# L0 self attention of a two-layer decoder: the softmax row sums made by products with a tile of ones

**Profile.** One profiled execution on the slowest core, in us unless ns is written; L12 is line 12 of the kernel. 1 busy time (PEld: TensorE's weight loads), 2 busy tenths in 40 slices (PEclk: granted clock), 3 DMA queues, 4 the chain that ended last, 5 costly groups with the idle time before them and its releaser, 6 DMA issues.

```text
span 471.1 us, 8592 instructions; the slowest of 8 cores (470.4 to 471.1 us)
## 1 busy us (share of the span) xinstructions
PE 459.1 (97%) x3020; PEld 386.0 (82%) x3020; DVE 251.8 (53%) x578; ACT 289.8 (62%) x815; POOL 301.4 (64%) x288
## 2 busy tenths in 40 slices
PE   8999999999999999999999999999999999999995
PEld 6877557687777767699999899998869999999973
DVE  3777463555664576714645444454444455444544
ACT  5799416656656662536887767677704676666821
POOL 2177753666665946643998787887840586696861
PEclk9999999999999999999999999999999999999998
DMA  7978549546434363000298424224250376530000
GB/s 206 326 235 224 199 127 314 184 122 236 130 146 161 126 212 120 1 1 1 70 283 291 163 91 159 109 101 169 89 179 1 119 259 205 199 113 2 1 0 22
DMA packets 12377, 67.14 MB, mean 143 GB/s; under 512 B 2224, under 2 KB 2736, under 8 KB 4784
## 3 DMA queue, kind: packets, MB, share of 16 engines
q1 hardware_dynamic: 12336, 66.60, 42.9%
HBM read 66.34 MB, written 0.26 MB: 141 GB/s over the span
## 4 chain that ended last, share of the span: by engine, by line
PE 84%; ACT 4%; DVE 4%; issue 3%; POOL 2%; DMA 2%; SPq 0%; POOLq 0%; ACTq 0%; DVEq 0%
PE bank L55 51%; PE bank L2113 5%; PE bank L1000 3%; PE bank L992 3%; PE bank L2135 2%; PE bank L910 2%; PE bank L1035 2%; DMA w_raw<-in_a_wq 2%; PE bank L319 2%; PE bank L325 1%; PE bank L320 1%; PE bank L755 1%; ACT a_pb L585 1%; PE bank L1822 1%; PE bank L1811 1%
## 5 line engine op out<-in xcount | busy, mean ns | idle before, releaser
L180 POOL TENSOR_TENSOR w_low<-w_raw,w_high 128x512 fp32r<-128x512 f32 x158 | 202.0, 1298 | 56.9 <-ACT w_high L166 52.3
L166 ACT ACTIVATE w_high<-w_raw 128x512 fp32r<-128x512 f32 x148 | 84.6, 631 | 1.2 <-DMA w_raw<-in_a_wq 1.2
L55 PE MATMUL bank<-xT_high,w_high 128*128 128x256 f32 (+1 forms) x176 | 50.5, 287 | 0.4 <-DVE w_low L183 0.2
L55 PE MATMUL bank<-xT_high,w_low 128*128 128x256 f32 (+1 forms) x176 | 49.9, 284 | 0.0
L55 PE MATMUL bank<-xT_low,w_high 128*128 128x256 f32 (+1 forms) x176 | 49.9, 284 | 0.0
L1657 POOL TENSOR_TENSOR a_pb<-a_pb,a_rinv 128x512 f32<-128x512 f32 (+1 forms) x32 | 25.8, 827 | 32.5 <-DVE a_rinv L1776 32.5
L1709 ACT ACTIVATE a_pb<-bank,a_nmax 128x256 f32<-128x256 f32 x64 | 26.4, 417 | 13.5 <-DVE a_nmax L1768 12.2
L55 PEld LDWEIGHTS bank<-xT_high,w_high 128*128 128x128 f32 x176 | 33.1, 188 | 1.1 <-DVE w_low L183 0.5
L55 PEld LDWEIGHTS bank<-xT_low,w_high 128*128 128x128 f32 x176 | 33.1, 188 | 0.1
L55 PEld LDWEIGHTS bank<-xT_high,w_low 128*128 128x128 f32 x176 | 33.1, 188 | 0.0
L2113 PE MATMUL bank<-x_xT,w_raw 128*128 128x128 f32 x256 | 31.0, 275 | 0.0
(11 more groups left out here) (303 smaller groups left out, 1278.3 us busy)
## 6 DMA issues: line engine op xcount, KB each, us to landing
w_raw<-in_x_wq SPq DMA_DIRECT2D x16, 1024.0 KB, 6.1
w_raw<-in_x_wo SPq DMA_DIRECT2D x16, 1024.0 KB, 6.3
w_raw<-in_a_wo SPq DMA_DIRECT2D x9, 1024.0 KB, 9.8
w_raw<-in_a_wq SPq DMA_DIRECT2D x8, 1024.0 KB, 7.7
w_raw<-in_x_wk SPq DMA_DIRECT2D x3, 1024.0 KB, 18.0
w_raw<-in_x_wv SPq DMA_DIRECT2D x3, 1024.0 KB, 9.9
w_raw<-in_f_w SPq DMA_DIRECT2D x2, 1024.0 KB, 6.2
w_raw<-in_a_wk SPq DMA_DIRECT2D x1, 1024.0 KB, 5.8
```

Of the source, the lines that this page charges most:

```text
L55: last = nc.tensor.matmul(out, lhsT, rhs, start=start and i == 0, stop=stop and i == len(passes) - 1, skip_group_check=cover)
L166: self.nc.scalar.activation(self.high[:, slot, c], raw, ACT.Copy).then_inc(self.m.high_act, 1)
L180: self.nc.gpsimd.tensor_tensor(self.low[:, slot, c], raw, f32(self.high[:, slot, c]), ALU.subtract).then_inc(self.m.low_pool, 1)
```

**Old kernel.**

| what | before |
|---|---|
| median time (3 runs) | 473.8 us (472.99 to 474.17) |
| the profiled execution: time / span of the slowest core | 473.22 us / 471.1 us |
| spans of the 8 cores | 470.4 to 471.1 us |
| granted TensorE clock, by core | 0.996 to 1.000 |
| TensorE matmul busy, share of the span | 97% |
| ScalarE / VectorE / GpSimd busy | 62% / 53% / 64% |

**Reference program.**

```python
scores = jnp.einsum('bqhd,bkd->bhqk', q, k1) / jnp.sqrt(jnp.float32(HD))
scores = jnp.where(causal, scores, -jnp.inf)
weights = jax.nn.softmax(scores, axis=-1)
attn = jnp.einsum('bhqk,bkd->bqhd', weights, v1)
return attn.reshape(b, t, H * HD) @ wo_w.T + wo_b
```

**Patch.** The exponentials lose their accumulators. A tile `ones` [128, 2, 32] is made once by GpSimd; it has ones in the columns of the even or the odd head of a strip and zeros in the others. `attend` follows each four products with the values by four with the ones, from the same turned probabilities, into columns 128 to 255 of the same bank, so that each output element has its row sum beside it. VectorE then takes the reciprocal of 128x128 sums out of PSUM and multiplies. The small reciprocals on VectorE, `spread` on GpSimd, `turn_sums` on TensorE and the copy of its result on ScalarE go.

```diff
 def gpsimd(pool):
-        for t in (kd, pick_h, pick_l, vd):
+        for t in (kd, pick_h, pick_l, vd, ones):
             last = nc.gpsimd.memset(f32(t[:]), 0.0)
         last.then_inc(m.zeroed, 1)
+        pool.wait_ge(m.zeroed, 1)
+        for odd in range(2):
+            last = nc.gpsimd.memset(ones[:, odd, odd * HD0:(odd + 1) * HD0], 1.0)
+        last.then_inc(m.ones_made, 1)
...
-        def spread(c, qt):
-            pool.wait_ge(m.inv_done, outputs(c, qt))
-            if c:
-                pool.wait_ge(m.rt_ready, outputs(c - 1, qt))
-            heads_of = rinv[:, qt].rearrange("p (o s) -> p s o", o=2).unsqueeze(3)
-            nc.gpsimd.tensor_copy(rexp[:, qt].rearrange("p (s o d) -> p s o d", o=2, d=HD0),
-                                  heads_of.to_broadcast([P, STRIPS, 2, HD0])).then_inc(m.spread, 1)
...
 def scalar(act):
                     last = nc.scalar.activation(pv[:, i], SB[u % 3][:, i * wd:(i + 1) * wd], ACT.Exp,
-                                                bias=nmax[:, u % PBUF, i:i + 1],
-                                                accum_out=rsum[:, c % 2, qt, j + i:j + i + 1])
+                                                bias=nmax[:, u % PBUF, i:i + 1])
...
-            if u >= 7 and (u - 7) % UN in (0, 4):
-                c, qt = (u - 7) // UN, (u - 7) % UN // 4
-                act.wait_ge(m.rt_ready, outputs(c, qt))
-                nc.scalar.activation(rt[:, qt], sums_turned(qt), ACT.Copy).then_inc(m.rt_out, 1)
...
 def output(dve, c, qt):
-        dve.wait_ge(m.rt_out, outputs(c, qt))
+        dve.wait_ge(m.o_ready, 3 * c + 1 + 2 * qt)
+        nc.vector.reciprocal(rt[:, qt], sums_of(qt)).then_inc(m.inv_done, 1)
+        dve.wait_ge(m.inv_done, outputs(c, qt))
         nc.vector.tensor_tensor(of[:, qt], OB[qt][:, 0:P], rt[:, qt], ALU.mult).then_inc(m.of_done, 1)
...
 def vector(dve):
-            if u >= 2 and (u - 2) % UN in (1, UN - 1) and u - 2 < UB:
-                c, qt = (u - 2) // UN, (u - 2) % UN // 4
-                dve.wait_ge(m.exp_done, u - 1)
-                nc.vector.reciprocal(rinv[:, qt], rsum[:, c % 2, qt]).then_inc(m.inv_done, 1)
...
 def attend(b):
             for half in range(2):
-                for strip in range(STRIPS):
...
-                    last = nc.tensor.matmul(OB[qt][strip * STRIP:(strip + 1) * STRIP, 0:P], vd[:, kt, odd],
-                                            pt[:, unit % TBUF, at], start=odd == 0 and kt == 0,
-                                            stop=odd == 1 and half == 1, skip_group_check=True)
+                for left, at in ((vd, 0), (ones, P)):
+                    for strip in range(STRIPS):
...
+                        weights = vd[:, kt, odd] if left is vd else ones[:, odd]
+                        last = nc.tensor.matmul(OB[qt][strip * STRIP:(strip + 1) * STRIP, at:at + P], weights,
+                                                pt[:, unit % TBUF, head], start=odd == 0 and kt == 0 and left is vd,
+                                                stop=odd == 1 and half == 1, skip_group_check=True)
             last.then_inc(m.o_ready, 1)
-
-        def turn_sums(c, qt):
-            pe.wait_ge(m.spread, outputs(c, qt))
-            nc.tensor.transpose(sums_turned(qt), rexp[:, qt], k.ident[:]).then_inc(m.rt_ready, 1)
...
-            if u >= 6 and (u - 6) % UN in (0, 4):
-                turn_sums((u - 6) // UN, (u - 6) % UN // 4)
...
-                if u == UB + 3:
-                    turn_sums(NCH - 1, 1)
```

More of the change, by code:

```diff
@@ L383, in l0_self_attention @@
     qs = sb("qs", [P, 2, PAIR, S], R)
-    nmax, rsum = sb("nmax", [P, PBUF, 4]), sb("rsum", [P, 2, NT, HPC])
-    rinv = sb("rinv", [P, NT, HPC])
-    rexp, rt, of = (sb(n, [P, NT, P]) for n in ("rexp", "rt", "of"))
+    nmax = sb("nmax", [P, PBUF, 4])
+    ones = sb("ones", [P, 2, STRIP])
+    rt, of = (sb(n, [P, NT, P]) for n in ("rt", "of"))
     pb = sb("pb", [P, PBUF, 4, P])
@@ L397, in l0_self_attention @@
     bias_kv, scale_kv, sign_k, low_k = (cols[:, NCH + i:NCH + i + 1] for i in range(4))
-    m = semaphores(k, "a0", "cst cst2 kv_in x_in0 x_in1 kv_hi kv_lo x_hi x_lo kv_made kv_done kf_hi kd_done "
+    m = semaphores(k, "a0", "ones_made cst cst2 kv_in x_in0 x_in1 kv_hi kv_lo x_hi x_lo kv_made kv_done kf_hi kd_done "
                    "vt_ready vd_out cst_split zeroed picks q_ready q_hi q_lo st_ready st_act st_dve s_ready "
-                   "max_done exp_done inv_done spread rt_ready rt_out t_ready out_act out_dve o_ready of_done o_hi o_lo o_hi_last o_lo_last "
+                   "max_done exp_done inv_done t_ready out_act out_dve o_ready of_done o_hi o_lo o_hi_last o_lo_last "
                    "y_ready bias_done")
@@ L410, in outputs, with sums_of @@
         return NT * c + qt + 1
-    def sums_turned(qt):
+    def sums_of(qt):
         return OB[qt][:, P:2 * P]
@@ L490, in gpsimd @@
             last = c == NCH - 1
-            spread(c, 0)
             split(3 * c)
@@ L500, in gpsimd @@
                 split(3 * c + 1)
-            spread(c, 1)
             if not last:
@@ L763, in attend @@
                 pe.wait_ge(m.vd_out, 1)
+                pe.wait_ge(m.ones_made, 1)
             if b == 1:
@@ L769, in attend @@
             for half in range(2):
-                for strip in range(STRIPS):
[L771 to L774, removed]
-                    last = nc.tensor.matmul(OB[qt][strip * STRIP:(strip + 1) * STRIP, 0:P], vd[:, kt, odd],
-                                            pt[:, unit % TBUF, at], start=odd == 0 and kt == 0,
-                                            stop=odd == 1 and half == 1, skip_group_check=True)
+                for left, at in ((vd, 0), (ones, P)):
+                    for strip in range(STRIPS):
+                        if part == 0:
+                            odd, kt, unit, head = half, 0, 2 * b + half, strip
+                        else:
+                            odd, kt, unit, head = part - 1, half, 2 * b + strip // 2, strip % 2 * 2 + half
+                        weights = vd[:, kt, odd] if left is vd else ones[:, odd]
+                        last = nc.tensor.matmul(OB[qt][strip * STRIP:(strip + 1) * STRIP, at:at + P], weights,
+                                                pt[:, unit % TBUF, head], start=odd == 0 and kt == 0 and left is vd,
+                                                stop=odd == 1 and half == 1, skip_group_check=True)
             last.then_inc(m.o_ready, 1)
-        def turn_sums(c, qt):
-            pe.wait_ge(m.spread, outputs(c, qt))
-            nc.tensor.transpose(sums_turned(qt), rexp[:, qt], k.ident[:]).then_inc(m.rt_ready, 1)
         for u in range(3):
```

**Outcome.** Slower: a run takes 1.8% more time than it did.

The changed kernel took 482.27 us (median; 481.59 to 483.86) against 473.99 us for the kernel before on the same chip: ratio 1.0181, 95% interval 1.0156 to 1.0206, so 8.3 us or 1.8% slower.

A forecast was written before the change was run, and what follows sets the result against it. TensorE was taken as the bound, with ScalarE also full from 24 to 48 us. Net +3.9 us of TensorE work against 3 to 4.5 us of idle time given back made about nothing: 474.2 us, range 471.3 to 477.0.

The forecast's parts named there:

- The added work, 4.8 us, less 0.9 us of transposes: On TensorE: twelve attends get weight loads of 0.4 us more each, 4.8 us; eight transposes go, 0.9 us; net +3.9 us.
- A quicker ScalarE gives back 3 to 4.5 us: TensorE's idle time before scores' weight loads, transposes, stacks and attends: a quicker ScalarE returns 3 to 4.5 us of it.
- VectorE has room for eight 128x128 reciprocals: VectorE, busy 9.60 of 12 us, swaps small reciprocals for eight of 128x128 and has room, though not much; no time added.
- Only TensorE's work and its waits on other engines count: Inside the stage only TensorE's own work and idle time count, as TensorE is full there; what comes later inherits them.
- slower rival: TensorE's idle time is fixed issue time and VectorE's maxima; only added products count, +3.5 to 477.3 us; slower had 0.32.

**Why the prediction missed.**

The forecast was no measurable change, 474.2 us with a range of 471.3 to 477.0; the change made the kernel 1.8% slower (ratio 1.0181, 1.0156 to 1.0206), 482.3 us.

The main cause of the measured outcome is the added products with the ones. Put alone into the kernel before, they made it 6.2 us slower (ratio 1.0132, 1.0080 to 1.0184; 7.4 us by the medians), about three quarters of the loss. They cost in two ways: as TensorE's own work, and because TensorE's instructions run out. Three ratios to the kernel before split the loss another way: 1.0181 for the changed kernel, 1.0114 for the same kernel with the loads of weights and constants held back during the exponentials, and 1.0067 for that one with plain copies in place of the reciprocals. Times 473 us, the loss of 8.6 us is 3.2 us of late instructions, 2.2 us of reciprocals, and 3.2 us of products less what ScalarE and the eight transposes gave back. By the intervals of the ratios each of these three terms is known to about 1 us.

- *The added work, 4.8 us, less 0.9 us of transposes.* Right in mechanism and near in size as TensorE's own work: the weight loads of an attend span 0.81 us instead of 0.38, so 12 x 0.43 = 5.2 us. What it costs in time is less: with the products alone, the cores without a hole ended 3.8 us later, not 5.2.
- *A quicker ScalarE gives back 3 to 4.5 us.* This is the step that failed first. It read the idle time before the weight loads as idle time of TensorE. The weight loads overlap running matmuls: before the change TensorE's own waits between 18 and 80 us were three of 0.3 us, and with ScalarE relieved the weight loads before the scores still stood idle 3.2 us of 3.7. The accumulators taken away alone made the kernel 1.1 us faster (0.9975, 0.9953 to 0.9998), and the cores without a hole 1.4 us. The relief was mis-sized too: it was put at 0.15 us for each exponential, and ScalarE's busy time fell by 4.3 us in all (289.8 to 285.5 us), 0.07 for each of 64. With 1.1 in place of 3 to 4.5, the same sum gives 5.2 - 0.9 - 1.1 = 3.2 us, about what is left when the two other costs are out (3.2 us by the ratio, 3.7 by the medians of the cores' spans). That agreement is partly luck: the products alone cost the cores without a hole 1.4 us less than 5.2, as if they filled the same slack that a quicker ScalarE gives back, and no run tells how the two act together.
- *VectorE has room for eight 128x128 reciprocals.* They were put at nothing. One takes 948 ns, and a copy of the same shape 280 ns. VectorE's busy share was not the matter but its order: an attend waited 1.4 us for a product behind one reciprocal, and the output projection 1.36 us for the low part of the outputs (what is left when the high part is taken off) behind two. With the loads held back, copies in their place took 2.2 us off: the second wait went, and the first shrank to 0.8 us. Part of the second wait looks like a clash, though no run isolates it: the 128x128 subtraction that makes the low part took 1.37 us while GpSimd's subtraction of 1.26 us ran, 0.70 us at the same place with the copies, and 0.29 us on the next tile.
- *Only TensorE's work and its waits on other engines count.* The prediction had no term for the supply of instructions, and its slower rival (477.3 us) hadn't either. That rival is also mis-added: it takes 3.5 us for the added products, where the prediction's own figures give 4.8, or 3.9 less the transposes (477.7), and either way it lies above the range's end of 477.0. With twice the products in each attend, a stretch of 257 records of TensorE's queues is used up in about 8.3 us instead of 11, and when the instructions that follow it are queued behind loads TensorE stands still for 0.6 to 3.6 us; in the profiled execution each core has such a hole, and the kernel's time is that of the unluckiest. All eight stand at one of two places of the program, and end 1.3 to 1.6 us after an instruction transfer. With the loads kept out of the stage (and no weights late for it) no hole over 0.5 us is left, the cores end within 0.8 us instead of 6.0, and the median falls from 482.3 to 478.4 us. Another order of loads, with the mixtures' constants late, gained the kernel before nothing (1.0002); the order that helped the changed kernel was not tried there.
- *The slowest core, added up.* Core 5 ended 11.5 us later than the same core before. With the loads held back that core, with the same two waits on VectorE and no hole, ended at 476.3 us, 5.8 us later than before. Its hole took 3.6 us. Behind the hole the granted clock was 0.68, 0.50, 0.50 and 0.62 in the four us from 41 to 45, which is at most 1.7 us more. That makes 11.1.

The Trainium skill, "Runtime: NRT & Kernel Launch", section "Instruction fetch mechanics", says that a sequencer fetches blocks of 16 KiB by its own DMA queue while it runs the current one, and calls the cost of crossing a block "mostly hidden". The transfers in these traces are of 16,384 bytes, as it says; hidden they are in most of the span, but not where the loads fill the DMA engines, with some 3.2 us of the median at stake.

The Trainium skill, "VectorE: DVE Perf Modes", section "First, the fixed hardware budget", describes the reciprocal as an iterative divide with a repeat count of 8. No run here shows the count. What the traces show is a time that grows with the columns: 192 ns for 8 columns out of SBUF and 948 ns for 128 out of PSUM, by the two an estimated 6.3 ns a column, where a copy of 128 columns takes 280 ns in all.

What stays open is why one core's transfer begins at 33 us and the next core's at 38. With no load in flight a transfer began 2.2 to 3.3 us after TensorE passed one of the places where the holes stand, and with loads running about 4 to 10 us after, so most of the delay looks like queueing behind the loads. No record here shows when a transfer was asked for, so this isn't shown directly.

**What to carry to other kernels.**

Before work is moved to the engine that sets the end, look at that engine's own waits, not at the idle time of its weight loads: here the waits summed to 0.9 us, and relieving ScalarE was worth 1.1 us. Many short products add work and instructions, and where loads keep the DMA engines full the instructions can come late; the signature is a hole ended by issue between two instructions that wait for nothing, always at the same few places of the program but on some cores and not on others, with a spread of the cores' spans. A full-width reciprocal on VectorE cost three copies here: invert before the sums are spread over columns, as the kernel before did (192 ns), and keep it out of the order in front of what TensorE waits for.

**What the runs showed of the hardware.**

- A transfer of the instruction queue moves 16,384 bytes, mostly in 0.9 to 1.5 us. Each of the 19 holes over 0.5 us that are ended by issue, between 18 and 80 us in the traces of all ten kernels, ended 1.3 to 1.6 us after such a transfer had ended. In the changed kernel they stand after 699 or 956 records of TensorE's queues.
- Behind a hole of 3.6 us the granted clock fell from 1.00 to 0.50, but only once TensorE was at work again. In the changed kernel's profile it fell behind the holes of 1.6, 2.8, 3.1 and 3.6 us and not behind those of 0.6 to 1.3 us; with the mixtures' constants late, a hole of 3.0 us brought no fall. Stretches of core 5 of the changed kernel (us from and to and length, busy us of TensorE, its weight loads, VectorE, ScalarE and GpSimd, then granted clock, DMA share, GB/s):

```profile
39.00:40.00 1.00, 0.00 (x0) 0.00 (x0) 0.00 (x0) 0.00 (x0) 0.49 (x1) 1.00 0.75 230
...
41.00:42.00 1.00, 0.81 (x15) 0.50 (x14) 0.00 (x0) 0.00 (x0) 0.00 (x0) 0.68 1.02 193
42.00:43.00 1.00, 1.00 (x6) 0.73 (x4) 0.00 (x0) 0.00 (x0) 0.00 (x0) 0.50 1.26 187
43.00:44.00 1.00, 1.00 (x7) 1.00 (x6) 0.86 (x2) 0.01 (x1) 0.00 (x0) 0.50 1.03 183
44.00:45.00 1.00, 1.00 (x6) 0.96 (x6) 0.97 (x2) 1.00 (x3) 0.00 (x0) 0.62 0.92 258
45.00:46.00 1.00, 1.00 (x21) 0.80 (x23) 0.78 (x3) 0.84 (x3) 0.84 (x3) 1.00 0.98 295
```

- Taking the accumulators off 64 exponentials shortened ScalarE's busy time between 24 and 48 us by a sixth (23.5 to 19.8 us), and the kernel by 0.25%.
